# Graph attention and an expert layer on one core: mask bias evicted by ScalarE, one head product pass for each mask tile, 27 maxima ahead of attention

**Profiler page.** The page is one execution under the profiler, slowest core; times in us unless marked ns, Lnnn a source line. Parts: engine busy times, 40 slices in busy tenths (PEclk is TensorE's granted clock), DMA queues, the critical chain, the costliest instruction groups (busy, mean ns, idle before and its releaser), DMA issues.

```text
span 1382.2 us, 18230 instructions
## 1 busy us (share of the span) xinstructions
PE 1271.5 (92%) x6729; PEld 1071.3 (78%) x6729; DVE 1017.4 (74%) x2075; ACT 539.7 (39%) x1127; POOL 119.4 (9%) x123
## 2 busy tenths in 40 slices
PE   3899899999999989999999899999999995899993
PEld 2544466665555569999999899998999995889893
DVE  6999688899999949989899688877344346545430
ACT  4222276641111134454645455546111111546451
POOL 3100000000000000000000000000000001345451
PEclk9999999999999999999999999999999996899996
DMA  8100411012334332214130743305543434688865
GB/s 233 44 1 1 155 36 49 23 48 72 117 101 149 109 92 60 70 48 129 49 127 23 245 148 122 121 0 158 129 123 86 127 96 123 188 234 187 221 124 145
DMA packets 94750, 148.94 MB, mean 108 GB/s; under 512 B 33450, under 2 KB 63482, under 8 KB 94598
## 3 DMA queue, kind: packets, MB, share of 16 engines
q1 hardware_dynamic: 72273, 111.84, 26.6%
q0 software_dynamic: 7040, 22.50, 7.9%
q10 hardware_dynamic: 15348, 13.44, 3.1%
HBM read 107.55 MB, written 44.05 MB: 110 GB/s over the span
## 4 chain that ended last, share of the span: by engine, by line
PE 67%; DVE 13%; DMA 7%; ACT 4%; issue 4%; POOL 3%; ACTq 1%; SPq 1%; POOLq 0%; DVEq 0%
PE PS L763 25%; PE PS L838 13%; PE PS L662 13%; PE PS L689 3%; DVE put L1273 3%; DMA wslot<-token_weights,weightI 2%; PE PS L881 2%; PE PS L883 2%; PE PS L635 2%; PE PS L882 2%; ACT wjunk L934 2%; DMA W<-in_L_gnn_W_ah_dram 1%; DVE pick L1272 1%; DVE pr L1395 1%; PE PS L749 1%
## 5 line engine op out<-in xcount | busy, mean ns | idle before, releaser
L763 PE MATMUL PS<-hs,pr 125*125 125x193 f32 x2400 | 405.2, 331 | 14.9 <-DVE pr L1395 13.9
L763 PEld LDWEIGHTS PS<-hs,pr 125*125 125x125 f32 x2400 | 396.4, 190 | 20.7 <-DVE pr L1395 14.7
L662 PE MATMUL PS<-W,x1T 128*125 128x384 f32 x720 | 242.7, 488 | 0.7 <-ACT x1T L960 0.7
L1395 DVE SCALAR_TENSOR_TENSOR pr<-ex,CT 125x1250 f32<-125x1250 f32 x120 | 174.8, 1457 | 33.4 <-ACT ex L1040 31.3
L1040 ACT ACTIVATE ex<-tt,as 125x1250 f32<-125x1250 f32 x120 | 157.7, 1341 | 103.0 <-DVE tt L1387 102.6
L662 PEld LDWEIGHTS PS<-W,x1T 128*125 128x125 f32 x720 | 132.2, 188 | 84.3 <-ACT x1T L960 1.4
L1387 DVE SCALAR_TENSOR_TENSOR tt<-uB,as,vB 125x1250 f32<-125x1250 f32 x120 | 181.7, 1516 | 8.2 <-DMA vB<-uv_rows 8.2
L1352 DVE CUSTOM_DVE_ANT_0 junk<-asB,NEG 125x1250 bf16<-125x1250 f32 x120 | 167.3, 1461 | 0.3 <-DVE as L1369 0.3
L1485 DVE TENSOR_TENSOR EBl<-EBs,EBh 128x375 fp32r<-128x375 f32 x60 | 32.8, 550 | 99.5 <-ACT EBh L1094 99.1
L635 PE MATMUL PS<-xnT,W 128*128 128x417 f32 (+1 forms) x216 | 91.1, 526 | 6.5 <-DMA W<-in_L_gnn_W_ah_dram 6.5
L983 ACT ACTIVATE hsbuf<-PS 125x384 f32<-125x384 f32 x60 | 29.2, 486 | 164.5 <-PE PS L662 164.3
(11 more groups left out here) (212 smaller groups left out, 1819.6 us busy)
## 6 DMA issues: line engine op xcount, KB each, us to landing
W1s<-in_L_ffn_W_dram SPq DMA_DIRECT2D x8, 1536.0 KB, 10.5
h_rows<-hsbuf ACTq DMA_DIRECT2D x60, 187.5 KB
hs<-h_rows SPq DMA_DIRECT2D x12, 937.5 KB
emb_t<-embT SPq DMA_DIRECT2D x6, 1875.0 KB, 13.3
EBs<-emb_t SPq DMA_DIRECT2D x60, 187.5 KB, 3.0
asB<-logit_rows SPq DMA_DIRECT2D x12, 625.0 KB, 4.1
uB<-uv_rows SPq DMA_DIRECT2D x12, 625.0 KB
vB<-uv_rows SPq DMA_DIRECT2D x12, 625.0 KB
```

The lines of the kernel that those rows point to most:

```text
L662: mm = pe.matmul(PS[0:T, 6 + i % 2, 0:HALF], x1T[:, k, t * T:(t + 1) * T], W[b][:, k, c * HALF:(c + 1) * HALF], start=(k == 0), stop=(k == ...
L763: mm = pe.matmul(PS[0:T, b, r * 256:r * 256 + CP], pr[u % DEPTH][:, dt * T:(dt + 1) * T], hs[head % 2][:, st, :], start=(st == 0 and r == ...
L1395: v.scalar_tensor_tensor(out=pr[u % DEPTH][:, :], in0=ex[u % DEPTH][:, :], scalar=3.0e38, in1=CTf[:, st * CW:st * CW + N], op0=ALU.min, op ...
```

**Timings so far.**

| what | value |
|---|---|
| median of 3 runs | 1388.61 us (1386.87 to 1389.17) |
| profiled execution | 1383.93 us, span 1382.2 us |
| TensorE busy | 1271.5 us, 92% |
| VectorE busy | 1017.4 us, 74% |
| ScalarE busy | 539.7 us, 39% |
| 340 to 480 us | TensorE busy 140.00 us |
| 480 to 500 us | TensorE 16.81 us, VectorE 5.68 us |
| 540 to 560 us | TensorE 20.00 us, VectorE 20.00 us |
| 600 to 700 us | TensorE 97.81 us, VectorE 94.36 us |
| 800 to 900 us (no maxima left) | TensorE 100.00 us, VectorE 84.30 us |

**Computes.**

```python
# 1250 nodes, 20000 edges and a self loop for each node; D = 768, 4 heads of 192
x1 = relu(layernorm(x) @ W_ah + b_ah)
def gat_conv(x, src, dst, W, a_src, a_dst, b):
    h = (x @ W).reshape(N, H, C)
    as_n, ad_n = (h * a_src).sum(-1), (h * a_dst).sum(-1)
    e = leaky_relu(as_n[src] + ad_n[dst], 0.2)
    m = segment_max(e, dst)
    p = exp(e - m[dst])
    s = segment_sum(p, dst)
    alpha = p / (s[dst] + 1e-16)
    return segment_sum(alpha[:, :, None] * h[src], dst).reshape(N, H * C) + b
xs = [relu(gat_conv(x1, src, dst, W, a_s, a_d, b)) for three layers, all from x1]
x = x + relu(concatenate(xs, axis=1) @ W_out + b_out)
# then top-2 of 8 experts with a capacity: gate, gather, two products with silu, weighted scatter-add
x = x + ffn(layernorm(x))
```

**Patch.** The eviction of a transposed mask into NEG moves from VectorE's program to ScalarE's, as an activation with scale 1e30 and bias -1e30 between the stores of the head products. VectorE's loop over the mask tiles keeps the counts and the mask. Beside each mask tile TensorE does one head product pass instead of two; the other ten follow after the masks. Of layer three's 40 maxima 27 instead of 22 are taken before attention, and the other 13 are spread over the same 66 units.

```diff
-        MASK_PASSES = 2
+        MASK_PASSES = 1
...
-        M2_BEFORE = 22
+        M2_BEFORE = 27
...
+            def not_neighbour(s):
+                t = NT - 1 - s
+                for half_ in range(2):
+                    act.wait_ge(s_mt, 2 * s + half_ + 1)
+                    act.activation(NEG[:, 5 * half_:5 * half_ + 5, t * T:(t + 1) * T],
+                                   PSB[0:T, half_, 0:630].rearrange("p (k n) -> p k n", k=5)[:, :, 0:T],
+                                   ACT.Copy, bias=-BIG, scale=BIG).then_inc(s_neg, 1)
+            for s in range(NT):
+                while stored < H_FIRST + (PASSES[NG] + MASK_PASSES * (s + 1)) // KT:
+                    h_store(stored)
+                    stored += 1
+                not_neighbour(s)
             for i in range(stored, UV0_AT):
                 h_store(i)
...
-            for s in range(NT + 1):
-                if s < NT:
-                    t = NT - 1 - s
-                    tile_counts(t)
-                    if s >= 2:
-                        v.wait_ge(s_mt, 2 * (s - 1))
-                    v.tensor_scalar(maskb[s % 2][:, :], CTf[:, t * CW:t * CW + N], 1.0, None, ALU.min).then_inc(s_mask, 1)
-                if s >= 1:
-                    t = NT - s
-                    for half_ in range(2):
-                        v.wait_ge(s_mt, 2 * (s - 1) + half_ + 1)
-                        v.tensor_scalar(NEG[:, 5 * half_:5 * half_ + 5, t * T:(t + 1) * T],
-                                        PSB[0:T, half_, 0:630].rearrange("p (k n) -> p k n", k=5)[:, :, 0:T],
-                                        1.0, BIG, ALU.subtract, ALU.mult).then_inc(s_neg, 1)
+            for s in range(NT):
+                t = NT - 1 - s
+                tile_counts(t)
+                if s >= 2:
+                    v.wait_ge(s_mt, 2 * (s - 1))
+                v.tensor_scalar(maskb[s % 2][:, :], CTf[:, t * CW:t * CW + N], 1.0, None, ALU.min).then_inc(s_mask, 1)
             v.wait_ge(s_neg, 2 * NT)
```

**Predicted.** It took TensorE to bound the kernel up to attention and VectorE, at 3.40 us a unit, within it; with a neutral mask stage, waits shrinking by 3 to 4 us gave 1385.0 us, range 1381.5 to 1389.0, chance of faster 0.56.

**Effect.** Change in run time: -0.48%.

The changed kernel takes 1381.06 us (median of 5 runs, 1379.07 to 1382.32), the kernel before 1387.71 us beside it (5 runs, 1386.51 to 1389.17). The ratio is 0.9952, with a 95% interval of 0.994 to 0.9963: 6.65 us faster, where 3.6 us had been forecast.

The account below looks back on a forecast made before the run.

Parts of the forecast that it names:

- The mask stage is neutral: Mask stage: evictions move to ScalarE at 0.7 us each, TensorE still idles near 2 us, last head product within 1 us.
- The time saved on VectorE pays for five more maxima: Ahead of attention: twenty evictions leaving VectorE free 9.7 us; five more maxima take 7.75 us in time it sat idle.
- The 18.3 us: Ahead of attention: VectorE finishes its maxima early, then sits 18.3 us waiting for the first exponential.
- VectorE's unit of 3.40 us exceeds TensorE's 3.31 us: Attention: 18 maxima in 66 units make VectorE 3.40 us a unit, above TensorE's 3.31 us; 13 make it 3.28 us.
- The waits shrink by 3 to 4 of 5.2 us, since a maximum can still fall at a head change: Attention: TensorE's waits for the probabilities, 9.0 us less 3.8 us at the start, shrink by 3 to 4 us, not to nothing.
- a lower load: Attention: 13 maxima instead of 18 bring VectorE from 3.40 to 3.28 us a unit, below TensorE's 3.31 us.

**Why the prediction had the side right and the size wrong.**

**The main cause.** The kernel became 6.65 us faster because the maxima left in attention fall where VectorE has time for them; attention itself became 6.0 us shorter, 425.3 us against 431.3 us. Two costs went away.

The first is a place in a head. In the second to fourth unit of a head VectorE has no lead over TensorE, because it has just come out of the row sums of the head before, each of which waits for TensorE to finish a bank (in the first head, because attention has only started). One maximum, which takes 1.38 us, there turned a wait of 0.27 us for the probabilities into one of up to 1.66 us. With 18 maxima spread evenly six fell there; with 13 the even spread puts one on every fifth unit, and none does. With all 18 kept in attention, but outside these units, attention took 427.8 us, 3.5 us less than before.

The second is the room in a head. Heads 3 and 5 (counted from 0) held three maxima between the row sums of one head and the next, and hold two now. They took 34.9 and 35.0 us before, still 34.9 us each when the three were only moved away from the costly units, and 33.5 us with two. With all 18 in attention, clear of the costly units and with two in each of these heads, attention took 425.3 us, as in the changed kernel.

So it is not the number over the whole of attention: with 13 maxima, six of them in the second unit of a head, the kernel took 1390.46 us, more than the 1387.71 us of before.

**The mask stage is neutral: right.** Forecast was that twenty evictions at about 0.7 us on ScalarE shorten VectorE's part to about 1.6 us a tile, that TensorE idles near 2 us there all the same, and that the last head product ends within 1 us of where it did. The evictions took 0.69 us, a tile 1.64 us (transposes start at 313.18, 314.82 and 316.45 us), TensorE's idle time ahead of the transposes was 2.0 us against 2.1 us, and from the first start of a head product to the last it was 340.9 us in both kernels (155.4 to 496.3 us before, 154.2 to 495.1 us after). The move and the passes alone gave 1388.06 us, a ratio of 1.0003.

**The time saved on VectorE pays for five more maxima: not needed.** They go into idle time, as forecast, but there was room for them before. The 18.3 us read as VectorE's wait for the first exponential are two waits, 14.3 us ahead of the first probabilities and 4.0 us ahead of the third, and five maxima at 1.38 us are 6.9 us. With 27 maxima ahead of attention and the evictions left on VectorE the kernel took 1381.15 us, and VectorE still sat 7.4 us ahead of the first probabilities. The saving was mis-sized as well: 9.7 us were forecast, but with the move and the passes alone this idle time rose from 14.3 to 20.6 us, by 6.3 us. The profile's row of the twenty evictions adds up to 8.7 us, and VectorE now waits 2.0 us for the last of them on ScalarE.

**VectorE's unit of 3.40 us exceeds TensorE's 3.31 us: wrong as an average.** The sum added durations. The trace starts a maximum every 1.38 us where 1.46 us and a read of 0.09 us were added: VectorE's operations overlap at their ends. The next operation starts 1.43 us after its exponent and 1.39 us after its product (starts at 500.42, 501.85 and 503.24 us in the trace before). That makes 2.82 + 18/66 x 1.38 = 3.20 us a unit. The sum also left out the row sums, 1.3 us a head where they run back to back, and TensorE's transposes of finished heads, with which heads 2 and 4 take 36.25 and 35.5 us in the changed kernel, against 33.5 us in heads 3 and 5 without them. So VectorE was no bound over the whole of attention, as attention of 425.3 us with 18 well placed maxima shows, but heads 3 and 5 took 1.4 to 1.5 us longer with three maxima than with two, in both places tried.

**The waits shrink by 3 to 4 of 5.2 us, since a maximum can still fall at a head change: the mis-sized term, and the step that failed.** Two things were off. The 5.2 us were read from the matmuls; the probabilities are the stationary operand, which a weight load puts into TensorE ahead of the matmul, so what waits first for them is the weight load, with 7.8 us in 505 to 735 us against 5.1 us on the matmuls there. And which units the maxima fall in was not worked out: a line of arithmetic shows that 13 over 66 units miss the places that cost. The weight loads' waits fell by 5.9 us, to 1.9 us, where 3 to 4 us had been forecast. The Trainium skill (Perfetto Trace Analysis, Identifying the Most-Contended Engine) holds that the share of time in which matmuls are busy is no good measure of how close TensorE is to its limit, as its instructions are pipelined, and that the busy share of the weight loads is to be read instead. This trace agrees: from 505 to 735 us the weight loads' busy time rose by 6.1 us (220.24 to 226.34 us), about what attention gained, and the matmuls' by 4.9 us (223.90 to 228.76 us).

**The forecast of 1385.0 us, 1381.5 to 1389.0,** missed the low end by 0.4 us. It was counted from 1388.61 us, and the kernel before took 1387.71 us beside the changed one, so the low end by itself was missed by less than that shift of 0.9 us. The gain is the clearer miss: 3.6 us forecast and 6.65 us measured, most of it the mis-sized waits. The 0.65 us between the gain and attention's 6.0 us is not explained; single executions of these kernels differ by more than that. That the side came out right is in part luck: the prediction counted on a lower load, and it was the even spread of 13 over 66 units, which it had not worked out, that kept the maxima clear of the costly units and left two in heads 3 and 5.

**What to carry to other kernels.**

Work fitted into the gaps of a pipeline costs by where it falls: find the units in which the feeding engine has just lost its lead (here behind a step that waits for the consumer), list which units an even spread hits, and try placing the work by hand before moving it elsewhere. Count also what each stretch can hold, since work kept away from one end may come out late at the other. Read the waits of the operand that is really produced last, the weight load where the stationary one is; and before paying for room on an engine, look whether it sits idle there already.

**What the runs showed of the hardware.**

Operations of VectorE follow each other faster than their durations say: maxima of 1.46 us with a read of 0.09 us start every 1.38 us (at 399.87, 401.25 and 402.63 us in the trace before). ScalarE evicts a transposed mask of 125x625 from PSUM in 693 ns where VectorE took 479 ns; the move alone left the time as it was (ratio 1.0003).
